# Ten expert tiles placed among the last batch's steps, from a first table of tiles

### Which function is being tuned?

```python
h = tok(x)       # depthwise conv, pointwise conv, relu, pool by 2, real(fft2), layernorm
h = h + attn(layernorm(h))      # 12 heads, decayed causal scores, gate, output projection w_o, layernorm
h = h + moe(layernorm(h))

def moe(x, Wg, bg, W1, b1, W2, b2):          # 8 experts, hidden size 768
    logits = x @ Wg + bg
    top_vals, top_idx = top_k(logits, 2)
    gates_k = softmax(top_vals)
    ...
    acc += (relu(flat_x @ W1e + b1e) @ W2e + b2e) * ge[:, None]    # for each expert e
```

### Which lines change?

A first table is made in the second-last step of the pipeline, from the counts up to batch 5 (counting from 0), of complete tiles alone; the first ten of them are run from it, unrolled, among the steps of c for the last batch, which is no longer a step of the pipeline. A second table covers the other 44. W1 is loaded about one step earlier, and the last scores lie elsewhere in SBUF, so that they don't stand where W1 goes. The scatter of batch 6 is split in its two halves, with the first inverse deviation of batch 7 between them; the scatter of batch 7 is split too, with a send between. Transposed rows take bank 0 and down products bank 6, each for both parities; the last batch's c uses banks 1 and 7. `keep_clock` goes from the last batch.

```diff
...
 MAXTILES = (2 * TOK + 127 * E) // 128
+EARLY = 10
...
+            return ps[at] if final(c) else bank("C", name, k)
+
         def pipeline(eng, run):
 
...
         def shifted(p, part, k):
...
-                run(j, j % 2, j // 2)
-            with eng.Fori(2, MAXTILES // 2 - 1) as jj:
+            with eng.Fori(EARLY // 2, MAXTILES // 2 - 1) as jj:
                 for p in range(2):
                     run(jj * 2 + p, p, jj)
...
+                if final(b):
+                    sp.wait_ge(cosine_ps.sem, cosine_ps.count(B - 1))
+                    sp.wait_ge(av_ps.sem, av_ps.count(B - 2))
+                    load_w1(sp, range(1, E))
                 if c is not None:
                     sp.wait_ge(resid_sb.sem, resid_sb.count(c))
+                    landed = resid_late[0] if final(b) else resid_out
                     sp.dma_start(total[ds(c * S, S), :].rearrange("(t p) d -> p t d", p=CH),
-                                 resid[:, ds(c * NC_, NC_), :]).then_inc(resid_out.sem, 16)
+                                 resid[:, ds(c * NC_, NC_), :]).then_inc(landed.sem, 16)
...
-                if isinstance(b, int) and b == B - 1:
-                    sp.wait_ge(av_ps.sem, av_ps.count(B - 1))
-                    load_w1(sp, range(1, E))
-                    sp.dma_start(b2_rows, a["b2"].partition_broadcast(128)).then_inc(b2_in.sem, 16)
...
-
-            sp.wait_ge(fill_at_sb.sem, fill_at_sb.count(0))
-            fill_regions(sp, range(0, E // 2))
-
-            sp.wait_ge(table_sb.sem, table_sb.count(0))
-            sp.wait_ge(scattered.sem, scattered.count(B - 1))
-            sp.wait_ge(filled.sem, 16 * E)
-            sp.wait_ge(empty_in.sem, empty_in.count(0))
...
+            sp.wait_ge(table_sb.sem, table_sb.count(0))
+            sp.wait_ge(xT_ps.sem, xT_ps.count(B - 1))
+            sp.wait_ge(x2_sb.sem, x2_sb.count(B - 2))
+            load(0, 0, 0)
+            load(1, 1, 0)
+            sp.wait_ge(av_ps.sem, av_ps.count(B - 1))
+            sp.dma_start(b2_rows, a["b2"].partition_broadcast(128)).then_inc(b2_in.sem, 16)
+            load(2, 0, 1)
+            load(3, 1, 1)
+            sp.wait_ge(resid_sb.sem, resid_sb.count(B - 1))
+            sp.dma_start(total[(B - 1) * S:TOK, :].rearrange("(t p) d -> p t d", p=CH),
+                         resid[:, (B - 1) * NC_:NT, :]).then_inc(resid_late[1].sem, 16)
+            for j in range(4, 8):
+                load(j, j % 2, j // 2)
+            sp.wait_ge(fill_at_sb.sem, fill_at_sb.count(0))
+            fill_regions(sp, range(0, E // 2))
+            load(8, 0, 4)
+            load(9, 1, 4)
+
+            sp.wait_ge(table_sb.sem, table_sb.count(1))
+            sp.wait_ge(scattered.sem, scattered.count(B - 1))
+            sp.wait_ge(filled.sem, 16 * E)
+            sp.wait_ge(empty_in.sem, empty_in.count(0))
...
-            def scatter(c):
+            def scatter(c, choices=(0, 1)):
                 pool.wait_ge(slots_sb.sem, slots_sb.count(c))
-                apart(pool)
-                for k in range(2):
+                if final(c) and 0 in choices:
+                    nc.gpsimd.tensor_tensor(idle[0:1, 5:6], idle[0:1, 1:2], idle[0:1, 1:2], ALU.add)
+                elif 0 in choices:
+                    apart(pool)
+                for k in choices:
                     for i in range(NC_):
...
-                    scatter(c)
+                    scatter(c, (0,))
+                    inverse_std(b, 2, cvar_sb, crstd_sb, 0)
+                    scatter(c, (1,))
...
-            pool.wait_ge(resid_out.sem, resid_out.count(B - 1))
+            pool.wait_ge(resid_out.sem, resid_out.count(B - 3))
+            inverse_std(B - 1, 3, cvar_sb, crstd_sb, 1)
+            for j in range(3):
+                send(j, j % 2, j // 2)
+            scatter(B - 1, (0,))
+            send(3, 1, 1)
+            scatter(B - 1, (1,))
+            for j in range(4, EARLY):
+                send(j, j % 2, j // 2)
+            for landed in resid_late:
+                pool.wait_ge(landed.sem, 16)
             tiles(pool, send)
...
+                    keep_b1()
                     keep_gate(b, 0)
+                    act.wait_ge(table_sb.sem, table_sb.count(0))
+                    act.wait_ge(w1_in.sem, w1_in.count(0))
+                    act.wait_ge(b1_sb.sem, b1_sb.count(0))
+                    act.wait_ge(av_ps.sem, av_ps.count(B - 1, 0))
+                    weights(0, 0)
                     keep_gate(b, 1)
+                    act.wait_ge(av_ps.sem, av_ps.count(B - 1, 1))
+                    weights(1, 1)
...
+            row_tile(0, 0)
+            row_tile(1, 1)
+            hidden(0, 0)
+            norm_o(B - 1)
+            weights(2, 0)
+            row_tile(2, 0)
+            hidden(1, 1)
+            weights(3, 1)
+            norm_x2(B - 1)
+            row_tile(3, 1)
+            keep_x2T(B - 1, 0)
+            keep_x2T(B - 1, 1)
+            hidden(2, 0)
+            weights(4, 0)
+            row_tile(4, 0)
+            hidden(3, 1)
+            weights(5, 1)
+            row_tile(5, 1)
+            hidden(4, 0)
+            weights(6, 0)
+            row_tile(6, 0)
             act.wait_ge(fill_at_sb.sem, fill_at_sb.count(0))
             fill_regions(act, range(E // 2, E))
...
+            hidden(5, 1)
+            weights(7, 1)
+            row_tile(7, 1)
+            hidden(6, 0)
+            weights(8, 0)
+            row_tile(8, 0)
+            hidden(7, 1)
+            weights(9, 1)
+            row_tile(9, 1)
+            act.wait_ge(table_sb.sem, table_sb.count(1))
...
+            act_tile(8, 0, 4)
+            act_tile(9, 1, 4)
             tiles(act, act_tile)
...
+            def tile_table(late):
+
+                n = MAXTILES - EARLY if late else EARLY
+                cols = slice(EARLY, MAXTILES) if late else slice(0, EARLY)
+                gone, gone_by = (past[:, 0:n], past_n[:, 0:n]) if late else (early_past, early_step)
+                own_t.begin(late)
+
...
+                def upon(ins):
+                    ins.then_inc(own_t.sem, 1)
+                    dve.wait_ge(own_t.sem, own_t.after(1))
+
+                dve.wait_ge(n_ps.sem, n_ps.count(late))
+                nc.vector.tensor_copy(n_f[:, :], ps[1][:, 0:E]).then_inc(n_sb.sem, 1)
+                dve.wait_ge(n_sb.sem, n_sb.count(late))
+                if late:
+                    nc.vector.tensor_tensor(fill_at[0:1, :], n_f[0:1, :], small[0:1, 2, 0], ALU.add
+                                            ).then_inc(fill_at_sb.sem, 1)
+                upon(nc.vector.tensor_scalar(n_i[:, 0], n_f[:, :], 127.0 if late else 0.0, None, ALU.add))
+                upon(nc.vector.tensor_scalar(n_i[:, 1], n_i[:, 0], 7, None, ALU.logical_shift_right))
+                upon(nc.vector.tensor_copy(nt_f[:, :], n_i[:, 1]))
+                if late:
+                    upon(nc.vector.tensor_tensor(nt_f[:, :], nt_f[:, :], taken[:, :], ALU.subtract))
+                    upon(nc.vector.tensor_tensor(step_of[:, :], next_step[:, :], nt_f[:, :], ALU.subtract))
+                else:
+                    upon(nc.vector.tensor_scalar(step_of[:, :], nt_f[:, :], -1.0, float(REGION // 128),
+                                                 ALU.mult, ALU.add))
+                upon(nc.vector.tensor_tensor_scan(end_f[:, :], ones[:, 0:E], nt_f[:, :], 0.0, ALU.mult, ALU.add))
+                upon(nc.vector.tensor_tensor(
+                    gone[:, :, :], jcol[:, 0:n].unsqueeze(2).to_broadcast([128, n, E]),
+                    end_f[:, :].unsqueeze(1).to_broadcast([128, n, E]), ALU.is_ge))
+                upon(nc.vector.tensor_tensor(gone_by[:, :, :], gone[:, :, :],
+                                             step_of[:, :].unsqueeze(1).to_broadcast([128, n, E]), ALU.mult))
+                upon(nc.vector.tensor_reduce(e_of[:, cols], gone[:, :, 0:E - 1], AX.X, ALU.add))
+                upon(nc.vector.tensor_reduce(tiles_before[:, cols], gone_by[:, :, 0:E - 1], AX.X, ALU.add))
+                upon(nc.vector.tensor_tensor(blk[:, 0, cols], tiles_before[:, cols],
+                                             late_j[:, 0:n] if late else jcol[:, 0:n], ALU.add))
+                row = blk[0:1, 0, cols]
+                if late:
+                    upon(nc.vector.tensor_scalar(blk[:, 1, cols], blk[:, 0, cols], -1.0, float(EMPTY // 128),
+                                                 ALU.mult, ALU.add))
+                    upon(nc.vector.tensor_tensor(blk[:, 1, cols], blk[:, 1, cols], gone[:, :, E - 1], ALU.mult))
+                    upon(nc.vector.tensor_tensor(blk[:, 2, cols], blk[:, 1, cols], blk[:, 0, cols], ALU.add))
+                    row = blk[0:1, 2, cols]
+                upon(nc.vector.tensor_scalar(table[0:1, 1, cols], row, 128.0, None, ALU.mult))
+                nc.vector.tensor_copy(table[0:1, 0, cols], e_of[0:1, cols]).then_inc(table_sb.sem, 1)
+                dve.wait_ge(table_sb.sem, table_sb.count(late))
+                if not late:
```

(196 more changed lines are left out.)

83 lines of the change are left out of this document (10 added, 73 removed).

### What did one profiled run look like?

The page is one execution under the profiler, slowest core; times in us unless marked ns, Lnnn a source line. Parts: engine busy times, 40 slices in busy tenths (PEclk is TensorE's granted clock), DMA queues, the critical chain, the costliest instruction groups (busy, mean ns, idle before and its releaser), DMA issues.

```text
span 676.2 us, 15586 instructions
## 1 busy us (share of the span) xinstructions
PE 608.4 (90%) x4649; PEld 502.4 (74%) x4650; DVE 356.3 (53%) x1259; ACT 282.2 (42%) x683; POOL 247.9 (37%) x340
## 2 busy tenths in 40 slices
PE   2888899898998999999989789999999999999981
PEld 1785657575675767757658679999999999999981
DVE  3465577877787777764553333444344443444440
ACT  2247254361634527144250114454454544545440
POOL 2022233626527173342625042334343343433431
PEclk9989899997999979799899699999999999999996
DMA  3411333121011210010104742332332323323224
GB/s 98 140 52 35 117 165 89 48 53 35 21 45 46 51 46 17 11 36 18 48 18 139 219 125 40 55 49 47 55 46 50 49 47 55 46 50 48 48 31 148
DMA packets 44990, 42.86 MB, mean 63 GB/s; under 512 B 15693, under 2 KB 41765, under 8 KB 44780
## 3 DMA queue, kind: packets, MB, share of 16 engines
q1 hardware_dynamic: 29436, 25.29, 13.4%
q0 software_dynamic: 14160, 16.53, 13.0%
q10 hardware_dynamic: 1360, 0.60, 0.4%
HBM read 27.24 MB, written 17.42 MB: 66 GB/s over the span
## 4 chain that ended last, share of the span: by engine, by line
PE 72%; POOL 8%; issue 7%; DVE 4%; ACT 3%; SPq 2%; DMA 2%; POOLq 0%; ACTq 0%; DVEq 0%
PE ps L1721 16%; PE ps L1704 11%; PE ps L1478 7%; PE ps L1709 7%; POOL routed L642 5%; PE ps L1437 5%; PE ps L1405 3%; PE ps L1504 3%; PE ps L1541 2%; PE ps L1420 2%; PE ps L1737 2%; PE ps L1456 2%; PE ps L1409 2%; POOL rstd L616 1%; PE ps L1375 1%
## 5 line engine op out<-in xcount | busy, mean ns | idle before, releaser
L1721 PE MATMUL ps<-w,wide 128*128 x648 | 116.7, 330 | 3.9 <-issue 1.9
L947 ACT ACTIVATE area<-store 128x1158 f32 x54 | 63.2, 1170 | 123.4 <-DVE wide L1338 122.0
L1721 PEld LDWEIGHTS ps<-w,wide 128*128 128x128 f32 x648 | 103.9, 190 | 9.7 <-issue 9.5
L684 POOL DMA_INDIRECT total<-wide,dest x54 | 84.2, 1560 | 25.4 <-issue 13.5
L1704 PE MATMUL ps<-wide,area 128*128 128x128 f32 x648 | 82.4, 278 | 0.0
L1704 PEld LDWEIGHTS ps<-wide,area 128*128 128x128 f32 x648 | 80.5, 194 | 0.1
L1355 DVE SCALAR_TENSOR_TENSOR wide<-ps,gate_of,x_area 128x192 f32<-128x192 f32 x54 | 22.6, 418 | 103.1 <-PE ps L1721 103.1
L613 POOL TENSOR_TENSOR minus<-fill,mv 125x3 f32<-125x3 f32 x32 | 11.9, 373 | 173.5 <-DVE mv L1010 173.4
L368 POOL TENSOR_TENSOR idle<-idle 1x1 f32<-1x1 f32 x62 | 11.3, 183 | 170.4 <-DVE wide L1355 138.3
L1338 DVE TENSOR_SCALAR wide<-ps,area 128x128 f32<-128x128 f32 x162 | 46.9, 345 | 39.4 <-issue 35.4
L642 POOL DMA_INDIRECT routed<-x,slots x48 | 59.2, 1233 | 17.5 <-issue 17.5
(11 more groups left out here) (184 smaller groups left out, 1059.0 us busy)
## 6 DMA issues: line engine op xcount, KB each, us to landing
x_area<-routed SPq DMA_DIRECT2D x54, 129.5 KB, 2.0
w<-in_w POOLq DMA_DIRECT2D x1, 4608.0 KB, 14.4
store<-in_w SPq DMA_DIRECT2D x8, 384.0 KB
x_area<-in_x SPq DMA_DIRECT2D x7, 375.0 KB
total<-resid SPq DMA_DIRECT2D x8, 281.2 KB
out_rows<-total SPq DMA_DIRECT2D x1, 2250.0 KB, 9.1
store<-in_w SPq DMA_DIRECT2D x16, 96.0 KB
x_area<-in_x SPq DMA_DIRECT2D x14, 72.0 KB
```

The source lines that it names most:

```text
L684: nc.gpsimd.indirect_dma_start(total, bass.IndirectOffsetOnAxis(ap=dest[p][:, 0:1], axis=0), yo[p][:, :], None, compute_op=ALU.add).then_i ...
L947: nc.scalar.activation(w1[p], store[:, ds(e, 1), :].rearrange("p o w -> p (o w)"), ACT.Copy).then_inc(w1_sb.sem, 1)
L1721: last = mm(ps[6 + p][:, 0:D], hid[p][:, m, :], w2[:, ds(e, 1), m, :].rearrange("p o d -> p (o d)"), start=(m == 0), stop=(m == FC - 1))
```

### What were the times without the change?

| what | value |
|---|---|
| time, median of 3 runs | 683.43 us (680.92 to 684.13) |
| time of the profiled execution | 678.08 us |
| span of the profile | 676.2 us |
| TensorE matmul busy | 608.4 us (90%) |
| VectorE / ScalarE / GpSimd busy | 356.3 / 282.2 / 247.9 us |
| TensorE share of the chain that ended last | 72% |
| down products (L1721), 648 matmuls | 116.7 us |
| copies of W1 of one expert (L947), 54 | 63.2 us, mean 1170 ns |
| weighing a down product out of PSUM (L1355), 54 | 22.6 us, mean 418 ns |
| accumulating stores (L684), 54 | 84.2 us, mean 1560 ns |

### What was expected?

TensorE was taken to wait 40.8 us for the last batch's serial tail, then to set the time at 4.53 us a tile. 40.8 - 5 - 3 - 6 = 27 us less gave 656 us, range 646 to 669.

### Faster or slower?

New time over old: 0.9576, so faster.

| | before | changed |
|---|---|---|
| time, median | 682.17 us (679.93 to 684.13) | 653.63 us (649.37 to 656.02) |
| ratio | | 0.9576 (0.9515 to 0.9637) |
| profiled execution / its span | 678.08 / 676.2 us | 654.16 / 652.3 us |
| TensorE matmul busy / matmuls | 608.4 us / 4649 | 586.1 us / 4449 |

The account below looks back on a forecast made before the run.

Parts of the forecast that it names:

- The stretch to be filled, 40.8 us: TensorE between the last batch's output projection and the first expert matmul: 40.8 us, to be filled by ten tiles, 45.3 us.
- The last batch's own matmuls, 5 us: Last batch's matmuls, now standing between the early tiles on TensorE: about 5 us that the change does not save.
- The first table, 3 us of delay: First table ahead of the second-last step's score masking on VectorE: an estimated 3 us of delay from the table's 5.4.
- Waits in the new order, 6 us: Early tiles held up by the normalisation, the second table and scatters interleaved with sends: some 6 us together.
- One PSUM bank for down products, the case in which the time would have been 694 us: Transposed rows and down products, one bank each: 0.7 us wait per tile, 54 tiles lose 38 us; slower by over 0.5%: 0.03.
- The tile's period, 4.53 us, taken as the same before and after: Expert tiles after the tail: TensorE sets the time, one tile in 4.53 us; no gain forecast there.

### Why was the prediction right in sum, and where two of its steps were wrong?

The prediction was 656 us (646 to 669), faster with a chance of 0.95; measured were 653.63, against 682.17. The main cause is the forecast one: between the last batch's output projection and the first expert matmul lay 40.9 us in the kernel before and 0.1 in the changed one, because tiles from the first table are ready there. That the total came within 3 us of the forecast is luck all the same, as two unforeseen terms stood against each other. Point by point:

- **The stretch to be filled, 40.8 us.** Right; the two traces differ by 40.8 there. Ten tiles were enough: tile 10's rows were there when TensorE came to it, since from the down product of tile 6 on no tile takes more than 4.53 us.
- **The last batch's own matmuls, 5 us.** About right. Between the tiles they take 0.89 (transposes), 1.48 (router) and about 1.3 (ranks and totals), 3.7 in all.
- **The first table, 3 us of delay.** The delay itself was near: the table held up the score masking, and up to the last batch's second group of score products the step lost 2.0 us. The step failed, and by the most, in what it left out, the clock. Behind gaps of 0.66 to 0.96 us between small groups of matmuls the granted clock fell from 1.00 to the lower level, and the stretch from those score products to the end of the output projection took 26.9 us at 0.51 where it had taken 15.3. The whole stretch cost 13.5 us where 3 were put down. With 18 products of the identity, whose results are not used, in those gaps and the table left in place the clock stayed at 1.00 and the kernel took 643.14 us, 10.5 less than the changed kernel. The Trainium skill, "TensorE: Matmul & The Clock Gate", section "A second HAM failure mode: psum-queue depth-cycling", says of another kernel that short idle times between groups of matmuls made the clock swing between its levels; the trace agrees as to the fall, with no gap over 0.96 us in the 5 us ahead of it. That the table's delay brought the fall is not shown. With the table made earlier the median was 647.39 us and the clock still fell in the profiled execution. In the kernel before with nothing but the register load moved, where there is no first table, it fell in the same step too, for some 7 us. Why it stayed low longer in the changed kernel, some 27 us, stays open.
- **Waits in the new order, 6 us.** The size was near. From the down product of tile 0 to that of tile 6 the tiles lost 13.1 us: 3.7 are the last batch's matmuls; TensorE's waits are 1.0 ahead of tile 1's down product, 2.5 for the second normalisation, which waits for the scatter of batch 6 to land, and 2.9 for the ReLU half behind the second table, 6.4 in all. Most of the other 3 us are matmuls at the lower clock, to which it fell behind the two longer waits (a down product of 3.44 us where it takes 1.95 at the upper level). The split of batch 6's scatter cost nothing that the median shows: with the scatter in one piece the wait fell from 2.52 to 0.31 us, and the kernel took 653.55 us, the same.
- **One PSUM bank for down products, the case in which the time would have been 694 us.** Rightly held unlikely. The tile's period is 4.53 us with one bank, and 4.53 with two when the register load alone is moved in the kernel before.
- **The tile's period, 4.53 us, taken as the same before and after.** This was the second wrong step, in the other direction. 4.53 was read from two of the first tiles of the kernel before; from the sixth on it took 4.62 and 4.77 in turn, and the 47 tiles from tile 6 on took 219.8 us before and 211.7 after, 8.1 less. In the kernel before VectorE's register load of the expert number stood between the weighing of a tile and the ReLU half that the next down product needs; with that one line moved behind the ReLU half it took 674.42 against 681.22 us, and those tiles 211.7. In the changed kernel the load is only a part of it: with the load put back in its old place there, the kernel took 656.85 us against 653.63, in ranges that overlap, and those tiles 214.0, so 5.8 of the 8.1 us are left without the moved load. The longer of VectorE's two gaps was then 0.77 us instead of 0.93; why is open.

So the sum came out near by terms that it did not have. In the traces everything but the 47 steady tiles gained 15.8 us where 27 were forecast, mainly because of the clock; the steady tiles gained 8.1 where nothing was forecast; and the rest of the 28.5 us lies between the two profiled executions and the medians. With the clock held up by the unused products, everything but the steady tiles gained 29.4 us in the trace: the mechanism of the forecast was sound, and the clock was what it lacked.

### What carries over to other kernels?

When work is moved into a serial tail, also read the step ahead of it: a clock fall there cost 11.6 us in the profiled execution, and 18 products of no use gave 10.5 us back. Look at the clock in more than one execution: a step that keeps it in one trace can lose it in the next. Read the steady period over many turns and not from the first two, and look at what an engine does in "issue" on the loop that sets it; a register load has its place behind the work that others wait for. What a change moves by the way, such as one line of a function cut in pieces, can be worth several us by itself (6.8 of 681 here).

### What did the runs show of the hardware?

- Gaps under 1 us stood ahead of a fall of the clock: in the changed kernel 0.66, 0.78 and 0.96 us in the 5 us up to 349.3 us, then the lower level for some 27 us. At a mean of 0.51 TensorE was busy without a break for 26.86 of them by the profile's count.
- The same gaps went either way. In the kernel before they were 0.66, 0.71 and 0.67 us, and the clock kept 1.00; with the register load alone moved, which leaves that step as it was, the gaps were the same and the clock was at the lower level for 6.8 us. In the traces of the changed kernel's variants without products in the gaps (0.66 to 1.04 us) it stayed low for 10.2 us (load put back), 13.7 (table earlier) and 23.9 (scatter in one piece).
- A register load on VectorE from a table in SBUF, together with the register work of the loop, shows as 0.49 to 0.93 us of "issue" ahead of the next instruction, and it isn't listed as busy. Moved behind the ReLU half in the kernel before, it left 0 and 0.21 us in turn between weighing and ReLU half.
